# Two reorderings in a graph, attention and expert kernel: layer 1's tile ends, and the seams of the mix

**Profile.** How to read it: one execution, slowest core, us unless ns; L and a number is a source line. 1 busy time by engine, 2 the same in 40 slices (tenths; PEclk the granted TensorE clock), 3 DMA queues, 4 the chain that set the end, 5 groups by cost and what they waited for, 6 DMA issues and landing times. The chain is left out here.

```text
span 2934.7 us, 55360 instructions
## 1 busy us (share of the span) xinstructions
PE 2520.3 (86%) x17601; PEld 2032.3 (69%) x17602; DVE 1467.8 (50%) x3341; ACT 813.2 (28%) x1642; POOL 503.6 (17%) x450
## 2 busy tenths in 40 slices
PE   2778799999999999889999995788888864999997
PEld 1445688888888888789999994455555542666665
DVE  5554777777777777511111112666565542444443
ACT  1443444444444444300000000122222112333332
POOL 3221000000000000000000001002122223666664
PEclk9989899999999999989999997899998876999998
DMA  4333111111111111122233334322111210344333
GB/s 156 101 100 82 45 61 59 63 64 65 65 65 65 63 65 65 53 98 94 97 101 102 102 102 161 128 63 63 47 41 50 76 39 15 62 65 63 64 63 47
DMA packets 168118, 218.74 MB, mean 75 GB/s; under 512 B 30773, under 2 KB 145597, under 8 KB 167559
## 3 DMA queue, kind: packets, MB, share of 16 engines
q1 hardware_dynamic: 140068, 176.12, 18.3%
q0 software_dynamic: 28000, 42.03, 7.3%
HBM read 123.48 MB, written 94.62 MB: 74 GB/s over the span
## 5 line engine op out<-in xcount | busy, mean ns | idle before, releaser
L834 PE MATMUL ph<-yh,counts 128*128 128x258 f16 x2401 | 584.8, 280 | 42.7 <-issue 24.0
L835 PE MATMUL pl<-yl,counts 128*128 128x256 f16 x2401 | 568.2, 273 | 0.0
L1057 PE MATMUL h_ph<-y2h,whole 128*128 128x256 f16 x2401 | 526.1, 273 | 8.1 <-DMA whole<-adj 8.1
L1058 PE MATMUL h_pl<-y2l,whole 128*128 128x256 f16 x2401 | 526.0, 273 | 0.0
L887 ACT ACTIVATE counts<-pc 128x392 fp8e4<-128x392 f32 x784 | 388.4, 496 | 392.5 <-PE pc L824 392.3
L834 PEld LDWEIGHTS ph<-yh,counts 128*128 128x128 fp8e4 x2401 | 349.8, 146 | 51.0 <-issue 50.8
L835 PEld LDWEIGHTS pl<-yl,counts 128*128 128x128 fp8e4 x2401 | 366.5, 153 | 0.5 <-issue 0.3
L1057 PEld LDWEIGHTS h_ph<-y2h,whole 128*128 128x128 fp8e4 x2401 | 349.5, 146 | 8.6 <-issue 8.2
L1058 PEld LDWEIGHTS h_pl<-y2l,whole 128*128 128x128 fp8e4 x2401 | 350.0, 146 | 0.5
L824 PE MATMUL pc<-hot_key,hot_lo 128*128 128x98 f16 x3136 | 274.1, 209 | 40.5 <-DVE hot_key L930 37.8
L824 PEld LDWEIGHTS pc<-hot_key,hot_lo 128*128 128x128 f16 x3136 | 219.4, 99 | 97.3 <-ACT counts L887 36.9
(11 more groups left out here) (298 smaller groups left out, 3365.3 us busy)
## 6 DMA issues: line engine op xcount, KB each, us to landing
adj<-counts SPq DMA_DIRECT2D x49, 784.0 KB, 3.4
whole<-adj SPq DMA_DIRECT2D x49, 784.0 KB, 4.6
we<-in_ffn_W SPq DMA_DIRECT2D x16, 512.0 KB, 8.9
xb<-in_x SPq DMA_DIRECT2D x7, 896.0 KB, 6.0
acc<-xr SPq DMA_DIRECT2D x7, 896.0 KB, 8.7
xnt<-xnt_sb SPq DMA_DIRECT2D x14, 448.0 KB, 4.2
xt<-xnt SPq DMA_DIRECT2D x49, 128.0 KB, 2.0
acc_in<-acc SPq DMA_DIRECT2D x49, 128.0 KB, 2.0
```

Of the source, the lines that this page charges most:

```text
L834: nc.tensor.matmul(ph[:, 0:D + 2], counts[b][:, :, hi], yh[:, hi, :], start=(hi == 0), stop=(hi == TILES - 1))
L835: last = nc.tensor.matmul(pl[:, 0:D], counts[b][:, :, hi], yl[:, hi, :], start=(hi == 0), stop=(hi == TILES - 1))
L1057: nc.tensor.matmul(ph[b][:, 0:D], whole[b][:, :, h], y2h[:, h, :], start=(h == 0), stop=(h == TILES - 1))
L1058: last = nc.tensor.matmul(pl[b][:, 0:D], whole[b][:, :, h], y2l[:, h, :], start=(h == 0), stop=(h == TILES - 1))
```

**Old kernel.**

| what | value |
|---|---|
| median of 3 runs | 2934.97 us (2934.92 to 2936.14) |
| the profiled execution's own time | 2936.41 us |
| its span | 2934.7 us |
| PE busy (TensorE) | 2520.3 us, 86% |
| DVE busy (VectorE) | 1467.8 us, 50% |
| ACT busy (ScalarE) | 813.2 us, 28% |
| POOL busy (GpSimd) | 503.6 us, 17% |
| mean granted TensorE clock | 0.943 of full speed |
| layer 1, stretch 330 to 1230 us | PE busy 830.69 us, DVE 649.78 us, ACT 407.49 us, clock 1.00 |
| mix, stretch 2000 to 2070 us | PE busy 59.63 us, DVE 48.65 us, ACT 17.40 us, clock 0.88 |

**Computes.**

```python
xn = _layernorm(x, axis=-1)
x = x + gnn(xn, edge_index, ...) + mix(xn[None], ...)[0]
x = x + ffn(_layernorm(x, axis=-1)[None], ...)[0]

# gnn: two of these, a relu between
agg = segment_sum(x[src], tgt) / max(count, 1)
out = agg @ W_l + b + x @ W_r

# mix
Q, K = elu(x @ Wq) + 1, elu(x @ Wk) + 1          # 8 heads of 32
msg = Q (K^T v) / (Q . sum K) ;  msg = layernorm(msg @ Wm, g1, b1)
h = relu(concatenate([x, msg]) @ W1) @ W2
out = x + layernorm(h, g2, b2)

# ffn: top 2 of 8 experts by logits, softmax of the two, gelu(xn @ W1[e] + b1[e]) @ W2[e] + b2[e]
```

**Patch.** In layer 1, VectorE's `tail` of a tile moves from the end of the next step into the step after that, between the second and the third block of one-hots and ahead of `look`; SyncE's store and fetch of the accumulator move with it. TensorE's and ScalarE's orders in layer 1 stay. In the mix, ScalarE does the four copies of the turned messages first in a step, and the deviation of the last feed's layer norm after them; TensorE does `counts` of s-1 inside the feed of s, before its fourth of seven tiles, instead of after it.

```diff
--- before.py
+++ after.py
@@ -799,12 +799,14 @@
                 sp.sem_inc(c_saved, 1)
                 if not last:
                     fetch_xt(t + 1)
-                if not first:
-                    store_acc(t - 1)
-                    fetch_acc(t)
+                if not isinstance(t, int) or t >= 2:
+                    store_acc(t - 2)
+                    fetch_acc(t - 1)
             fetch_xt(0)
             fetch_acc(0)
             over_tiles(sp, step)
+            store_acc(TILES - 2)
+            fetch_acc(TILES - 1)
             store_acc(TILES - 1)
 
         @block.gpsimd
@@ -981,14 +983,15 @@
                     if k == HEAD and not first:
                         head(t - 1)
                     if k == LOOK:
+                        if not isinstance(t, int) or t >= 2:
+                            tail(t - 2)
                         look(t, b)
                     if not last:
                         onehots(t + 1, k)
-                if not first:
-                    tail(t - 1)
             for k in range(BLOCKS):
                 onehots(0, k, first=True)
             over_tiles(dve, step)
+            tail(TILES - 2)
             head(TILES - 1)
             tail(TILES - 1)
 
@@ -1514,9 +1517,9 @@
                 nc.scalar.activation(gap[:], gap[:], ACT.Exp).then_inc(m_exp, 1)
 
             def step(s, first=False, last=False):
+                copies(m1t, m_tr1, m_m1t, s)
                 if not first:
                     stdev(1, mv[:, :, 1], s - 1, 1, 0)
-                copies(m1t, m_tr1, m_m1t, s)
                 if not last:
                     exps(s + 1)
                 relus(s, range(4))
@@ -1627,13 +1630,15 @@
                                                 start=(k == 0), stop=(k == 2 * KD - 1))
                     last.then_inc(m_h1, 1)
 
-            def feed(s, last_step=False):
+            def feed(s, first_step=False, last_step=False):
                 pe.wait_ge(m_h1t, s * 8 + 8)
                 if last_step:
                     pe.wait_ge(ln[1]["done"], s)
                 else:
                     pe.wait_ge(ln[0]["done"], s + 2)
                 for j in range(SUP):
+                    if j == SUP // 2 and not first_step:
+                        counts(s - 1)
                     for k in range(2 * KD):
                         last = nc.tensor.matmul(tile_cols(bank[0:4], j), h1t[:, k, j * P:(j + 1) * P], w2[:, k, :],
                                                 start=(k == 0), stop=(k == 2 * KD - 1))
@@ -1675,9 +1680,7 @@
                 if not first:
                     logits(s - 1, (m_h1t, s * 8 + 7))
                 hidden(s, (7,), last)
-                feed(s, last)
-                if not first:
-                    counts(s - 1)
+                feed(s, first, last)
             queries(0, True)
             attend(0, range(4), True)
             project(0)
```

**Predicted.** Layer 1 was taken as set by TensorE, the mix by the chain at each seam from feed to queries. A loss of 23 us and a gain of 35 summed to -12 us: 2923 us, range 2911 to 2936.

**After the run.** Run time stayed within half a per cent, down by 0.37%.

| | before | after |
|---|---|---|
| median of 6 runs each | 2935.62 us | 2925.59 us (2924.41 to 2928.22) |
| ratio after to before | | 0.9963, 95% interval 0.9952 to 0.9973 |
| span of the profiled execution | 2934.7 us | 2924.4 us |

The change makes the kernel 10.0 us faster, against 12 forecast. The two traces show where: each row is one landmark, in us from the span's start. The root multiply is layer 1's product of a tile's own features with their weights; the entering is VectorE's work on the counts, which gives each node its places in the experts' lists; a seam is the stretch between two steps of the mix, from a feed to the queries and the hidden layer behind it.

What follows compares the result with a forecast made beforehand.

Steps and rivals of the forecast that it cites:

- 23 us of loss in layer 1: Layer 1: TensorE late by 0.39 to 0.55 us a tile over 46 tiles, 18 to 25 us more, 23 taken.
- 35 us of gain in the mix: Mix: five seams at 6.4 us, about 3 at the first, about 4 behind the last feed; 39 at most, 35 taken.
- the wait of 4.06 us for the projection: Layer 1, VectorE ahead of a tile's tail: claimed to be slack, so that its removal shortens nothing.
- the tail's 1.34 us exceed the third block's slack: Layer 1: 1.34 us of tail against 0.95 us to spare makes TensorE 0.39 to 0.55 us late per tile.
- both waits leave the chain: Mix seams: TensorE's 1.74 us for the entering and 5.14 for the copies go; queries start some 6.4 us earlier.
- VectorE just keeps up: Mix seams: VectorE's normalisation and elus start over 4 us sooner, no longer following the entering, and should just keep up.
- the 0.5 us that was to come back in a wait for the first copy: Mix seams: about 0.5 us of the gain was to be lost again as TensorE waits for the first copy.
- The seams' size: Mix: five seams were to give 6.4 us each, 32 us, and the first seam about 3 us.
- Behind the last feed about 4 us: End of the mix: the last feed's normalisation was to start about 4 us earlier.
- The allowance from 39 to 35: Mix: the gain of 39 us at most was taken as 35, since VectorE may end last in places.
- The way to the other side: Mix: normalisation ahead of elus, table load between, gives only 15 us while layer 1 costs 25: 2945 us; slower 0.14.

**Why the prediction was right, and which of its steps missed.**

In layer 1 the change puts VectorE's `tail` of a tile ahead of the third block of one-hots; at a seam of two mix steps (from a step's feed to the queries and the hidden layer behind it) it puts ScalarE's copies ahead of the deviation and TensorE's counts inside the feed, so that the entering (VectorE's work on the counts) runs beside the feed. The prediction put 23 us of loss in layer 1 against 35 us of gain in the mix, 12 us in all. The kernel went from 2935.62 to 2925.59 us, 10.0 us faster (ratio 0.9963, 0.9952 to 0.9973). Run by itself, each half came out close to its term: with only layer 1 changed the kernel was 22.7 us slower, with only the mix changed 35.4 us faster. The first agreement rests on the right mechanism; the second is in part luck, as larger gains at the seams than forecast were offset by a clock that the forecast left out. **The main cause of the gain is that the counts, moved into the feed, take VectorE's entering off the seam of two mix steps: alone they bring 33.9 us. The main cause of its smallness is that in layer 1 the tail stands ahead of the third block of one-hots: that takes 22.7 us.** Point by point:

- **That the wait of 4.06 us for the projection, which the tail no longer has, was slack: right.** With the tail a step late but ahead of the fourth block, the wait is gone from the tail too, and layer 1, from its first to its last root multiply, takes 892.5 us, as it does unchanged (892.6 before). VectorE's idle time moved ahead of reading the sums: 4.59 us there in that kernel, 5.12 us in the changed one.
- **That the tail's 1.34 us exceed the third block's slack: right, at the upper end of its range.** The forecast was 0.39 to 0.55 us a tile, 1.34 us of tail less 0.95 us between the block's end and its first multiply, and up to 0.16 for the start of a released matmul. Layer 1 took 24.3 us more, over 46 tiles 0.53 each. It is 0.37 us of standing and 0.16 us of lost overlap with the root multiply (the product of the tile's own features) ahead of it: to subtract slack from work, count from where the waiting instruction could have started. VectorE took its work in the order written: `look`, which needs nothing of the tail, followed the second block at once in the kernel before (at 815.98 us, behind that block's last row at 815.09), and in the changed one starts at 829.42, where the tail's last operation (829.08, 0.42 us) is all but through. So a short job that nobody awaits held up the block behind it. The Trainium skill, "PSUM — Partial Sum Buffer", section "Engine vs sequencer instructions", says that VectorE's queue is strict FIFO; the trace agrees.
- **That both waits leave the chain and VectorE just keeps up: partly wrong.** Both waits, 1.74 us for the entering and 5.14 us for the copies, are gone at the second seam, and the queries start 7.2 us sooner after the feed's start (21.4 to 14.2), where 6.4 was forecast; the 0.5 us that was to come back in a wait for the first copy did not. But VectorE does not keep up: from the feed's end its chain of statistics, deviation, normalisation and first elu ends last, and the hidden layer waits 1.77 us for it. That cost was hidden by a gain that was not forecast either, as the queries took 6.18 us instead of 8.20 at the higher clock. With the copies alone moved, the same wait is 3.96 us, as the entering still stands ahead of the statistics.
- **The seams' size: right for four, wrong for the first and the last.** From the start of a feed to the turn behind the next hidden layers the five seams with queries went from 59.9, 66.8, 67.2, 66.5 and 66.5 us to 59.5, 60.0, 60.0, 60.0 and 60.0. That is 6.5 to 7.2 us at four of them, where 6.4 was forecast, but 0.4 at the first, where 3 was. No entering precedes the first; the queries start 2.7 us sooner there, and then TensorE stands 1.77 us for the elus. The last seam, without queries, gave 10.0 us (47.4 to 37.4), where it was counted as one of 6.4: the wait for the copies fell there from 6.15 to 0.94 us, and the eight matmuls behind it took 3.1 us instead of 6.0.

What the two moves in the mix gave apart and together, in us, from one profiled execution each:

| stretch | before | copies alone | counts alone | both, layer 1 unchanged |
|---|---|---|---|---|
| first seam | 59.9 | 59.6 | 59.9 | 59.6 |
| the next four seams, sum | 267.1 | 263.6 | 244.8 | 240.1 |
| last seam, without queries | 47.4 | 39.2 | 42.0 | 37.4 |
| from that turn to the next feed, sum of six | 83.3 | 82.1 | 81.0 | 89.3 |
| last feed's start to the turn behind it | 35.5 | 35.5 | 31.6 | 31.6 |
| last logits | 3.3 | 3.6 | 3.3 | 6.1 |
| whole execution | 2936.4 | 2922.0 | 2902.5 | 2902.6 |

- **The two moves do not add up, and mostly not at the seams.** By the medians the copies alone bring 19.2 us, the counts alone 33.9, and both 35.4, not 53.1. In the executions of the table it is 14.4 and 33.9 alone, 33.8 together, so 14.5 are missing. At the seams only 2.3 of them are (12.0 and 27.7 alone, 37.4 together). The stretches from that turn to the next feed, whose work and order are the same in all four kernels, miss 9.5, and the last logits 2.6: there it is the clock that differs. So the copies' order is worth about 9.7 us at the seams once the counts have moved (5.0 over the five with queries, the rest at the last), yet almost nothing in the whole.
- **The clock was missing from the sum, on both sides.** Before, the queries behind the 5.14 us of waiting took 8.20 us, the first 3.9 us of it at a granted clock of 0.50 (first row below); in the changed kernel they took 6.18, all at 1.00. On the other side, the stretch from that turn to the next feed, whose work is the same, went from 83.3 to 91.3 us over six steps: in this trace 8.0 us were lost beside the 37.4 won at the seams. The logits in it came at either clock, in both kernels. Whether the new order brings this loss is not shown: three kernels with the new mix took 91.3, 89.3 and 79.2 us for these stretches, two with the old mix 83.3 each.

The clock of those queries in the kernel before, then that of the logits in two steps of the changed kernel: stretch in us, its length, busy time and count of PE, PEld, DVE, ACT and POOL, the granted clock as a share of full speed, and the DMA.

```profile
2006.30:2010.20 3.90, 3.89 (x5) 1.85 (x6) 3.50 (x8) 2.48 (x4) 2.90 (x3) 0.50 0.03 2
...
2149.00:2155.00 6.00, 5.91 (x28) 5.91 (x28) 0.00 (x0) 0.04 (x1) 0.00 (x0) 0.50 0.00 0
2225.00:2229.00 4.00, 3.68 (x29) 3.68 (x30) 0.00 (x0) 0.27 (x1) 0.00 (x0) 0.88 0.00 0
```

The same 28 matmuls took 6.1 us (2149.1 to 2155.2) where the granted clock was 0.50, 1.2 GHz, and 3.7 us (2225.3 to 2229.0) where it was 0.88, mostly 2.4 GHz, each behind the same wait of 0.58 us for a copy. The kernel before shows both as well: 6.14 us in one step and 3.3 in another. What decides which one a step gets was not settled. It is also seen between kernels: the 79.2 us are those of the kernel with the tail ahead of the fourth block, whose mix has the same instructions, in an execution of 2893.76 us, 7 us below its median.

- **Behind the last feed about 4 us: right, then partly lost.** The statistics start 11.9 us sooner where the feed ends 7.5 sooner, so 4.4 us; but the last logits took 6.1 us instead of 3.3, and 9.2 us remain at the end of the entering. In all, the seams gave 37.4 us in the changed kernel's trace and the stretch from the last feed's start to the turn behind it 4.0, together more than the 39 that the forecast called the most, and 10.8 us (8.0 and 2.8) were lost to the clock beside them. The allowance from 39 to 35 was made for VectorE ending last, and not for the clock, so that the sum came out near is in part luck.
- **The way to the other side,** a table load of ScalarE between copies and elus that holds hidden layer and attention back, did not come. The loads take 1.28 us each; the one for the square root lies beside the statistics and the one for the exponential beside the normalisation, and the former costs 0.4 us (VectorE waits 0.79 us for the deviation instead of 0.37). The Trainium skill, "ScalarE: Activation LUTs", section "What ACT_TABLE_LOAD costs", gives about 1283 ns for the load and about 1380 ns for a drain with each switch. The trace agrees on the load. It shows no drain of that length: the copies end at 2023.87, the load starts at 2023.89 and the square root at 2025.18. By the measurement the switch costs 1.3 us here.

**What to carry to other kernels.**

Read a wait as a price only after asking what the waiting engine meets next: of two waits at one seam of 1.74 and 5.14 us, taking away the smaller one's cause was worth 33.9 us and the larger one's 19.2, since the smaller stood ahead of VectorE's whole chain; and most of what the larger one's brought in the trace, 8.2 of 13.1 us from the first feed to the last, came at the one seam without queries. Before work moves within an engine that has idle time, look up the slack of what it moves ahead of: 1.34 us of tail cost 22.7 us ahead of a block with 0.95 us to spare, and nothing ahead of the next block. When a change is made of several reorderings, time each alone, as a gain of 35 us and a loss of 23 hid in a result of 10; and where the parts do not add up, compare the stretches of the traces before blaming the chain, as here 12.1 of 14.5 us lay in stretches whose work was the same and whose clock differed.

**What the runs showed of the hardware.**

- TensorE's clock is part of the price of a wait. In the kernel with only the copies moved, 3.96 us of standing at the second seam were followed by eight matmuls at half speed, 6.3 us instead of 3.2, at a granted clock of 0.50 instead of 1.00, so that a hidden layer begun 3.2 us sooner after the feed's start (26.2 instead of 29.4 us) brought attention no sooner (32.4 us in both).
- Work behind one and the same pattern of waits ran at either level from step to step, 3.7 or 6.1 us for the logits. In the old mix the six stretches around them took 83.3 us in both kernels traced; in the new one they took 91.3, 89.3 and 79.2. The four runs of the kernel with 79.2 us went from 2893.76 us, the one traced, to 2903.78.
